# Moving the attention steps and the gathers of a fused attention and gated-FFN kernel, with a scratch table of two tiles instead of four

## The chip, the cores and the metric

The kernel runs on one core of a Trainium2 chip. The metric is the device time of one execution in microseconds. Engines: PE (TensorE), PEld (its weight loads), DVE (VectorE), ACT (ScalarE), POOL (GpSimd) and SP (SyncE, which only issues transfers here). The engines run side by side and meet at semaphores; each works through its own instructions in program order.

## The reference

Input x has 32 samples of 32 tokens of width 256. Four residual layers follow one another:

```python
x = x + attention(x, Wq, Wk, Wv, Wo, norms, k_blocks, v_blocks, table, lens)
x = x + einsum('bct,bcd->bdt', x, w1[cond])
x = x + einsum('bct,bcd->bdt', x, w2[subj]) + side[subj]
gate, up = lora(x, Wg, Ag, Bg, subj), lora(x, Wu, Au, Bu, subj)
x = x + lora(silu(gate) * up, Wd, Ad, Bd, subj)      # lora: x W + (x A[i]) B[i]
```

The attention is a paged one: the keys and values of the 32 tokens are normalised (keys also rotated) and written into cache blocks of 16 rows at the positions that the block table gives, and each token attends to the last 128 positions, 8 query heads over 4 key heads of 32. All is float32.

## The kernel before

**Groups and pairs.** The 32 samples make 8 groups `n` of 4 samples (128 token rows, one per partition) and 4 pairs `m` of two groups. The FFN runs over a pair (256 tokens), the attention over a group. Before them stands a start: block table, projections, q and k norms, places of the cache rows.

**Cache rows.** The old rows that a sample needs lie in at most 9 blocks of the cache. For a tile `t` of 8 samples POOL loads those blocks into `early` with two indirect transfers (`load_blocks(t)`, L620, one for keys and one for values; from t = 1 on it first waits until tile t - 1 has been scattered). SP then writes them, in 8 transfers of 144 KB in pieces of 128 bytes, as rows into the scratch table `table_rows` in DRAM (`scatter_rows(t)`, L533). The 1024 rows of the new tokens go there too (`new_rows`, L544). `prepare(n, r)` (L637) is called a gather here: it waits until tile n // 2 and the new rows stand in the table and until group n - 2 is done with the buffer (`o_psum`), and then issues five indirect transfers on POOL, four into `far[r]` and one into `near[r]`. There are two sets of these buffers, r = 0 and 1. The row numbers come from a constant (`own`, built from `TILE_AT`) and, for rows that the new tokens overwrite, from a computed number (L988 to L992).

**The order of the work is written out by hand.** Three lists of steps, `START_ORDER`, `FIRST_ORDER` and `LOOP_ORDER` (L124 to L147), are walked by POOL, ACT, DVE and PE, and each engine emits its own part of every step. Start handles the attention of groups 0 and 1 alone; first runs the FFN of pair 0 beside the attention of groups 2 and 3; the loop is run twice, for FFN 1 beside groups 4 and 5 and FFN 2 beside groups 6 and 7. The FFN of pair 3 follows alone. Since every engine is in order, the place of a step in the list is its place in each engine's queue.

**Steps of the attention** for a group, with suffix 0 or 1 for r: `kt` transposes the gathered keys on PE (L1342); `scores` multiplies them with q (PE L1363), DVE adds the mask and takes the maxima (L1066), ACT takes the exponentials (L775); `den` is DVE's reciprocal of the sums (L1078) and four multiplications on POOL (`normalise`, L655; L662 for the far part, L663 for the near part, each for two halves); `pt0` and `pt1` transpose the probabilities on PE (L1371, the near part L1377 in pt1), which wait for these multiplications; ACT copies the result of pt0 (L780), DVE that of pt1 (L1081, L1084); `pv` multiplies with the values (L1390, L1397) and ACT copies (L783); `wo` is the output projection (L1404), then DVE's addition to x (L1087, `x1`); `mix` applies both conditioned layers in one product (L1410), ACT adds the bias (L787); `xt` transposes x (L1418; it also waits until DVE has taken the maxima of the next group), `xf` splits it into a high part (ACT L790) and the rest (DVE L1090). `mask` is DVE's (L1045).

**Steps of the FFN.** Float32 products are made of three (high by high, low by high, high by low; `product`, L1421, the products at L1424). `gate f` and `up f` (f = 0 to 7) each make nine of them, `gate0` makes the first part of gate 0 to 2 at once, so that gate1 and gate2 have only three left. After `up f` ACT takes the tanh (L810), DVE makes `gs` and `hf` (L1102, L1105), ACT the high part of h (L800), DVE the rest (L1095). `gate f` waits from f = 3 on for hf of piece f - 3 (L1457). `down00` to `tail2` multiply with Wd and its adapter; `down_lora0` waits for all of h.

**Splitting weights.** In start and first, ("high", w), ("low", w) and ("split", w) split raw weights into a high part (ACT L796) and the rest (DVE L1165); ("use", w) is PE's wait for it.

**SP's queue** (L565 to L609): scatter 0, new rows, the small matrices, adapters and first halves of the weights, scatter 1, the second halves g1 and u1, scatter 2, then (after a wait for `mixer_psum`, which the product `compose(1)` gives) Wd, Ad, Bd, scatter 3, and the stores of the output.

Of the kernel before, what the change touches and what calls it, by code (L numbers as in the profile page):

```python
# [6 lines left out]
F32 = mybir.dt.float32  # L7
# [3 lines left out]
ALU = mybir.AluOpType  # L11
# [5 lines left out]
B, T, D = 32, 32, 256  # L17
# [3 lines left out]
BLOCK, WINDOW = 16, 128  # L21
NBLK = 257
CACHE_BLOCKS = 16 * NBLK
GB = P // T
# [4 lines left out]
OLD = 9  # L29
SLOTS = 11  # L30
WIDTH = SLOTS * BLOCK
BT = 8
NT = B // BT
# [9 lines left out]
TILE_ROWS = BK * BLOCK  # L43
TILE_AT = B * T + TILE_ROWS * np.arange(B // BT)
FF = 1024
# [30 lines left out]
def tables():  # L76
# [3 lines left out]
    def put(arr, where, name, v):  # L80
        lo, hi = where[name]
        arr[:, lo:hi] = v
# [30 lines left out]
    j, o = np.arange(WIDTH)[None, :] // BLOCK, np.arange(WIDTH)[None, :] % BLOCK  # L113
    put(c, C32, "own", (np.minimum(j, OLD - 1) * BT + s % BT) * BLOCK + o + TILE_AT[s // BT])
    return a, b, c
# [8 lines left out]
LOOP_ORDER = (  # L124
# [8 lines left out]
    [("mask", 0), ("kt", 0), ("scores", 0), ("mask", 1), ("kt", 1), ("den", 0), ("high", "a"), ("high", "g0"),  # L133
     ("scores", 1), ("first", 0), ("pt0", 0), ("prod", 0), ("pt1", 0), ("den", 1), ("gather", 0), ("load", 2), ("gather", 1),
     ("low", "a"), ("low", "g0"), ("pv", 0), ("pt0", 1), ("wo", 0), ("high", "b0"), ("pt1", 1), ("mix", 0), ("pv", 1),
# [8 lines left out]
     ("den", 1), ("gather", 0), ("load", 3), ("split", "ad"), "up7",  # L144
     ("use", "d0"), ("use", "d1"), "down00", ("xt", 0), ("xf", 0), "down01", ("split", "bd"), ("pt0", 1), "down10", ("pt1", 1),
     "down11", ("use", "ad"), "down_lora0", ("pv", 1), ("gather", 1), "down_lora1", ("wo", 1), "tail0", ("mix", 1), "tail1",
     ("xt", 1), ("use", "bd"), "tail2", ("xf", 1)])  # L147
# [14 lines left out]
def build(nc, x, table, lens, cond, subj, side, Wq, Wk, Wv, Wo, qs, ks, kb, vb, w1, w2,  # L162
          Wg, Wu, Wd, Ag, Bg, Au, Bu, Ad, Bd, c128, c96, c32, out):
    ctx = ExitStack()
    with ctx:
# [18 lines left out]

        table_rows = nc.dram_tensor("table_rows", (NEW_ROWS + NT * TILE_ROWS, KV), F32, kind="Internal").ap()
        mix_rows = nc.dram_tensor("mix_rows", (2, B, T * T), F32, kind="Internal").ap()
# [331 lines left out]
        def _(sp):  # L518
# [14 lines left out]
            def scatter_rows(t):  # L533

                for raw, come, out_sem, at in ((k_raw, k_in, k_out, 0), (v_raw, v_in, v_out, KH)):
                    sp.wait_ge(come, 16 * (t + 1))
                    for g in range(G):
                        lo = int(TILE_AT[t])
                        sp.dma_start(table_rows[lo:lo + TILE_ROWS, at + g * HD:at + (g + 1) * HD].rearrange(  # L539
                            "(p o) d -> p o d", o=BLOCK),  # L540
                            raw[:, g * BLOCK * HD:(g + 1) * BLOCK * HD].rearrange("p (o d) -> p o d", d=HD)
                        ).then_inc(out_sem[t], 16)

            def new_rows(half):  # L544

                sp.wait_ge(v_ready, 2 * half + 2)
                sp.wait_ge(k_ready, half + 1)
                lo = half * NEW_ROWS // 2
                sp.dma_start(table_rows[lo:lo + NEW_ROWS // 2, :].rearrange("(g p) c -> p g c", p=P),
                             new_kv[:, 4 * half:4 * half + 4, :]).then_inc(new_out, 16)  # L550
# [34 lines left out]
            gate_up("u1", Wu, 1, upper)  # L585
            scatter_rows(2)
            sp.wait_ge(mixer_psum, 2)
# [8 lines left out]
            sp.dma_start(bd_raw[:, :], Bd.rearrange("n r f -> (n r) f")).then_inc(w_in["bd"], 16)  # L596
            scatter_rows(3)

# [16 lines left out]
        def _(pool):  # L615
# [21 lines left out]
            def prepare(n, r):  # L637
# [6 lines left out]
                if t:  # L644
                    pool.wait_ge(o_psum, n - 1)
                seen = table_rows[0:NEW_ROWS + (t + 1) * TILE_ROWS, :]
                for s in range(GB):
# [196 lines left out]
        def _(dve):  # L844
# [144 lines left out]
            won, own = small("rows", B), c3("own")  # L989
            then(dve.scalar_tensor_tensor(moved_by[:, :], won, -1.0, own, ALU.add, ALU.subtract))  # L990
            then(dve.scalar_tensor_tensor(moved_by[:, :], won, 0.0, moved_by[:, :], ALU.is_gt, ALU.mult))
# [554 lines left out]
```

## Time and profile before

| What | Value |
|---|---|
| three runs, us | 248.65 (median), 248.05, 250.38 |
| the profiled execution, us | 248.65 |
| its span, first to last instruction, us | 246.4 |
| mean granted clock of PE | 0.965 of full |
| PE busy | 206.9 us, 84% |
| weight loads (beside PE) | 188.0 us, 76% |
| DVE, ACT, POOL busy | 57%, 43%, 32% |
| chain that ended last | PE 50%, DVE 19%, ACT 11%, POOL 7% |

The profile is of one execution. Times in its timelines count from the first instruction; the 2.25 us between span and device time lie around it. Stages in it: the start to 73.3 us, the first pair to 130.4, the two iterations of the loop to 172.8 and 215.1, the last FFN to the end.

### The profile page before, as it was taken

To read this page: it belongs to the slowest core of one execution; us is meant where nothing else is said; L and a number is where in the kernel's file an instruction comes from. 1 tells how busy PE (TensorE), PEld (TensorE's weight loads), DVE (VectorE), ACT (ScalarE), POOL (GpSimd) and SP (SyncE) were. 2 spreads that over 40 slices of the span, in tenths; PEclk is the share of its full clock that TensorE was granted. 3 is DMA by queue.
4 is the path that set the end of the run, shared out by engine and by line. 5 is a ranking of instruction groups with operands and counts; after the bars stand their busy time and mean duration, and the time that the engine had idled before them with its cause. 6 is when DMAs were issued, how large, how long until landed. Compare 5 with 4: busy or idle time off the path is not lost.

```text
span 246.4 us, 5099 instructions
## 1 busy us (share of the span) xinstructions
PE 206.9 (84%) x1995; PEld 188.0 (76%) x1995; DVE 141.6 (57%) x486; ACT 105.0 (43%) x290; POOL 79.1 (32%) x90
## 2 busy tenths in 40 slices
PE   2698769657759776989899999999999999899995
PEld 2576658546529666868788899888989988799994
DVE  5746879476555568557726764753665554336522
ACT  2144407598351294356421834632382372213310
POOL 3420027741677307002877400277240022000000
PEclk9999999977998995899999999999999999999999
DMA  5998899777977998700149870013300000000001
GB/s 166 262 178 112 160 181 274 242 174 117 181 245 166 200 131 208 88 0 3 39 117 192 160 138 6 0 45 106 109 0 4 0 3 0 22 23 3 0 3 43
DMA packets 64124, 25.25 MB, mean 102 GB/s; under 512 B 55780, under 2 KB 60836, under 8 KB 63524
## 3 DMA queue, kind: packets, MB, share of 16 engines
q1 hardware_dynamic: 60432, 14.07, 28.8%
q0 software_dynamic: 2944, 10.23, 16.5%
q10 hardware_dynamic: 724, 0.62, 0.8%
q8 instruction: 16, 0.26, 0.4%
q14 instruction: 8, 0.07, 0.1%
HBM read 17.83 MB, written 7.08 MB: 101 GB/s over the span
## 4 chain that ended last, share of the span: by engine, by line
PE 50%; DVE 19%; ACT 11%; POOL 7%; issue 5%; DMA 4%; SPq 3%; POOLq 1%; DVEq 0%
PE bank L1424 31%; ACT prob L775 6%; PE bank L1214 6%; DVE prob L1066 3%; DMA early<-in_kb,blk_i 3%; POOL far L648 3%; SPq L539 3%; POOL prob L662 2%; PE bank L1410 2%; PE bank L1390 2%; DVE gs L1102 2%; PE bank L1371 2%; DVE mask L1045 1%; PE bank L1203 1%; DVE low_raw L1112 1%
## 5 line engine op out<-in xcount | busy, mean ns | idle before, releaser
L662 POOL TENSOR_TENSOR prob<-prob,rden 128x512 f32<-128x512 f32 x16 | 18.0, 1126 | 82.3 <-DVE rden L1078 82.3
L1424 PE MATMUL bank<-xf_high,gu_high 128*128 128x256 f32 x128 | 39.4, 308 | 5.3 <-DVE gu_low L1165 4.3
L648 POOL DMA_INDIRECT far<-table_rows,place_i x32 | 31.2, 974 | 31.5 <-DVE place_i L1001 20.5
L775 ACT ACTIVATE prob<-prob,ntop,qscale 128x160 f32<-128x160 f32 x64 | 32.4, 509 | 15.7 <-DVE ntop L1072 15.7
L1424 PE MATMUL bank<-xf_high,gu_low 128*128 128x256 f32 x128 | 36.6, 286 | 0.0
L1424 PE MATMUL bank<-xf_low,gu_high 128*128 128x256 f32 x128 | 36.5, 285 | 0.0
L1424 PEld LDWEIGHTS bank<-xf_high,gu_high 128*128 128x128 f32 x128 | 24.8, 194 | 7.4 <-DVE gu_low L1165 4.5
L1102 DVE SCALAR_TENSOR_TENSOR gs<-th,bank 128x256 f32<-128x256 f32 x32 | 13.4, 418 | 24.4 <-ACT th L810 23.9
L810 ACT ACTIVATE th<-bank 128x256 f32<-128x256 f32 x32 | 11.9, 378 | 32.9 <-PE bank L1424 32.9
L1424 PEld LDWEIGHTS bank<-xf_low,gu_high 128*128 128x128 f32 x128 | 24.8, 194 | 0.1
L1424 PEld LDWEIGHTS bank<-xf_high,gu_low 128*128 128x128 f32 x128 | 24.7, 193 | 0.0
L1424 PE MATMUL bank<-d_high,h_high 128*128 128x256 f32 x64 | 19.9, 310 | 0.0
L1066 DVE CUSTOM_DVE_ANT_0 prob<-bank,mask 128x160 f32<-128x160 f32 x64 | 17.0, 320 | 4.8 <-PE bank L1363 4.8
L1424 PE MATMUL bank<-low_high,b_high 128*128 128x256 f32 x64 | 18.6, 291 | 0.1
L1424 PE MATMUL bank<-low_low,b_high 128*128 128x256 f32 x64 | 18.3, 286 | 0.0
L1424 PE MATMUL bank<-low_high,b_low 128*128 128x256 f32 x64 | 18.3, 286 | 0.0
L1424 PE MATMUL bank<-d_low,h_high 128*128 128x256 f32 x64 | 18.0, 281 | 0.0
L1424 PE MATMUL bank<-d_high,h_low 128*128 128x256 f32 x64 | 17.9, 280 | 0.0
L1363 PE MATMUL bank<-k_t,q_bd 64*128 64x160 f32 x128 | 12.0, 331 | 4.5 <-DVE k_t L1054 2.4
L800 ACT CAST h_high<-hf 128x256 fp32r<-128x256 f32 x32 | 12.8, 399 | 5.6 <-DVE hf L1105 5.4
L1214 PE MATMUL bank<-w_vkq,x_t 128*128 128x256 f32 x64 | 14.6, 384 | 0.0
L1363 PEld LDWEIGHTS bank<-k_t,q_bd 64*128 64x128 f32 x128 | 10.0, 204 | 5.8 <-DVE k_t L1054 2.6
(220 smaller groups left out, 524.5 us busy)
## 6 DMA issues: line engine op xcount, KB each, us to landing
table_rows<-early SPq DMA_DIRECT2D x32, 144.0 KB
table_rows<-far_probs SPq DMA_DIRECT2D x2, 512.0 KB, 4.0
gu_raw<-in_Wg SPq DMA_DIRECT2D x2, 512.0 KB, 5.1
gu_raw<-in_Wu SPq DMA_DIRECT2D x2, 512.0 KB, 6.1
d_raw<-in_Wd SPq DMA_DIRECT2D x2, 512.0 KB, 5.5
out<-xs SPq DMA_DIRECT2D x8, 128.0 KB, 2.1
xs<-in_x ACTq DMA_DIRECT2D x1, 512.0 KB, 4.6
xs<-in_x SPq DMA_DIRECT2D x1, 512.0 KB, 6.6
```

The lines of the kernel that those rows point to most:

```text
L539: sp.dma_start(table_rows[lo:lo + TILE_ROWS, at + g * HD:at + (g + 1) * HD].rearrange("(p o) d -> p o d", o=BLOCK), raw[:, g * BLOCK * HD: ...
L648: pool.indirect_dma_start(far[r][:, s, :], None, seen, bass.IndirectOffsetOnAxis(ap=far_i[:, GB * n + s:GB * n + s + 1], axis=0)).then_inc ...
L662: pool.tensor_tensor(v, v, over(scale, 2, P), ALU.mult).then_inc(prob_ready, 1)
L775: last = act.activation(v, v, ACT.Exp, bias=ntop[r][:, j:j + 1], scale=qscale[:, n, j:j + 1], accum_out=den[r][:, j:j + 1])
L800: act.copy(h_high[:, f, :], hf[f % 2][:, :]).then_inc(hhigh_ready, 1)
L810: act.activation(th[f % 3][:, :], FFN_BANKS[f % 3][:, 0:PAIR_TOK], ACT.Tanh, scale=0.5).then_inc(tanh_ready, 1)
L1066: last = dve.tensor_tensor_reduce(prob[twin(n)][:, j // 2, j % 2, :], b[(2, 0)[half] + j % 2][:, s * SPAN:(s + 1) * SPAN], mask[twin(n)][: ...
L1102: dve.scalar_tensor_tensor(gs[f % 2][:, :], th[f % 3][:, :], 1.0, b[:, 0:PAIR_TOK], ALU.add, ALU.mult).then_inc(gs_ready, 1)
L1214: last = pe.matmul(bank[dst][:, t * D:(t + 1) * D], x_t[:, k, 2 * i + t, :], w_vkq[:, k, cols], start=(k == 0), stop=(k == KD - 1))
L1363: last = pe.matmul(b[(2, 0)[half] + c][:, s * SPAN:(s + 1) * SPAN], q_bd[q, n, 2 * half + s, :, :, :].rearrange("p c h t -> p (c h t)"), k ...
L1371: last = pe.transpose(b[2 + half][:, j * P:(j + 1) * P], prob[twin(n)][:, 2 * half + j // 2, j % 2, 0:P], ident)
L1424: last = pe.matmul(dst, w[a], x[b], start=start and n == 0, stop=stop and n == 2)
```

## The change

The scratch table keeps two tiles of old rows instead of four, with the new rows between them: even tiles share one place, odd tiles the other. So tiles 2 and 3 can only be written once the gathers of pairs 0 and 1 have landed. SP gets that wait, and both scatters move behind the loads of Wd, Ad and Bd. In all three lists the gathers move: gather 1 of the start ahead of load 2; in first and loop gather 0 (with load 3 in first) from behind den 1 to a place behind pv 0 or mix 0. To release the buffer sooner, pt0, pt1, pv0, wo0 and mix0 stand one piece of the FFN or more earlier; xt0 and xf0 stand ahead of down00.

```diff
-TILE_AT = B * T + TILE_ROWS * np.arange(B // BT)
+TILE_AT = np.array([0, TILE_ROWS + B * T])
...
-    put(c, C32, "own", (np.minimum(j, OLD - 1) * BT + s % BT) * BLOCK + o + TILE_AT[s // BT])
+    put(c, C32, "own", (np.minimum(j, OLD - 1) * BT + s % BT) * BLOCK + o + TILE_AT[s // BT % 2])
...
 LOOP_ORDER = (
-    [("kt", 0), "lora", "adapt", ("scores", 0), ("mask", 1), "gate0", ("den", 0), "up0", "gate1", "up1", "gate2", "up2",
-     ("pt0", 0), "gate3", ("pt1", 0), "up3", ("pv", 0), "gate4", ("wo", 0), "up4", ("mix", 0), "gate5", "up5", ("kt", 1),
-     "gate6", "up6", ("scores", 1), ("mask", 2), "gate7", ("den", 1), ("gather", 0), "up7", "down00", ("xt", 0), ("xf", 0),
-     "down01", ("pt0", 1), "down10", ("pt1", 1), "down11", "down_lora0", ("pv", 1), ("gather", 1),
+    [("kt", 0), "lora", "adapt", ("scores", 0), ("mask", 1), "gate0", ("den", 0), "up0", "gate1", "up1",
+     ("pt0", 0), "gate2", ("pt1", 0), "up2", "gate3", ("pv", 0), ("gather", 0), "up3",
+     ("wo", 0), "gate4", ("mix", 0), "up4", "gate5", "up5", ("kt", 1),
+     "gate6", "up6", ("scores", 1), ("mask", 2), "gate7", ("den", 1), "up7", ("xt", 0), ("xf", 0), "down00", "down01", ("pt0", 1),
+     "down10", ("pt1", 1), "down11", "down_lora0", ("pv", 1), ("gather", 1),
      "down_lora1", ("wo", 1), "tail0", ("mix", 1), "tail1", ("xt", 1), "tail2", ("xf", 1)])
...
 START_ORDER = (
...
-     ("scores", 1), ("first", 0), ("pt0", 0), ("prod", 0), ("pt1", 0), ("den", 1), ("gather", 0), ("load", 2), ("gather", 1),
+     ("scores", 1), ("first", 0), ("pt0", 0), ("prod", 0), ("pt1", 0), ("den", 1), ("gather", 0), ("gather", 1), ("load", 2),
...
 FIRST_ORDER = (
...
-     ("kt", 0), ("prod", 1), ("scores", 0), ("mask", 1), "gate1", "up1", ("den", 0), "gate2", "up2", ("split", "g1"), "gate3",
-     ("split", "u1"), "up3", ("use", "g1"), "gate4", ("pt0", 0), ("use", "u1"), "up4", ("pt1", 0), ("split", "d0"), "gate5",
-     ("pv", 0), "up5", ("wo", 0), ("split", "d1"), ("mix", 0), ("kt", 1), "gate6", "up6", ("scores", 1), ("mask", 2), "gate7",
-     ("den", 1), ("gather", 0), ("load", 3), ("split", "ad"), "up7",
-     ("use", "d0"), ("use", "d1"), "down00", ("xt", 0), ("xf", 0), "down01", ("split", "bd"), ("pt0", 1), "down10", ("pt1", 1),
-     "down11", ("use", "ad"), "down_lora0", ("pv", 1), ("gather", 1), "down_lora1", ("wo", 1), "tail0", ("mix", 1), "tail1",
+     ("kt", 0), ("prod", 1), ("scores", 0), ("mask", 1), "gate1", "up1", ("den", 0), "gate2",
+     "up2", ("pt0", 0), ("pt1", 0), ("split", "g1"), "gate3", ("pv", 0), ("split", "u1"), "up3", ("wo", 0), ("use", "g1"), "gate4", ("mix", 0),
+     ("gather", 0), ("load", 3), ("use", "u1"), "up4", ("split", "d0"), "gate5", "up5", ("kt", 1), ("split", "d1"),
+     "gate6", "up6", ("scores", 1), ("mask", 2), "gate7", ("den", 1), ("split", "ad"), "up7", ("xt", 0), ("xf", 0),
+     ("use", "d0"), ("use", "d1"), "down00", "down01", ("split", "bd"), ("pt0", 1), "down10", ("pt1", 1), "down11",
+     ("use", "ad"), "down_lora0", ("pv", 1), ("gather", 1), "down_lora1", ("wo", 1), "tail0", ("mix", 1), "tail1",
      ("xt", 1), ("use", "bd"), "tail2", ("xf", 1)])
...
-        table_rows = nc.dram_tensor("table_rows", (NEW_ROWS + NT * TILE_ROWS, KV), F32, kind="Internal").ap()
+        table_rows = nc.dram_tensor("table_rows", (2 * TILE_ROWS + NEW_ROWS, KV), F32, kind="Internal").ap()
...
-                        lo = int(TILE_AT[t])
+                        lo = int(TILE_AT[t % 2])
...
-                lo = half * NEW_ROWS // 2
+                lo = TILE_ROWS + half * NEW_ROWS // 2
...
             gate_up("u1", Wu, 1, upper)
-            scatter_rows(2)
             sp.wait_ge(mixer_psum, 2)
...
             sp.dma_start(bd_raw[:, :], Bd.rearrange("n r f -> (n r) f")).then_inc(w_in["bd"], 16)
-            scatter_rows(3)
+            for t in range(2, NT):
+                for r in R:
+                    sp.wait_ge(kv_in[r], 16 * (GB + 1) * 2)
+                scatter_rows(t)
...
-                seen = table_rows[0:NEW_ROWS + (t + 1) * TILE_ROWS, :]
+                seen = table_rows if t % 2 else table_rows[0:TILE_ROWS + NEW_ROWS, :]
...
-            then(dve.scalar_tensor_tensor(moved_by[:, :], won, -1.0, own, ALU.add, ALU.subtract))
+            then(dve.scalar_tensor_tensor(moved_by[:, :], won, float(TILE_ROWS - 1), own, ALU.add, ALU.subtract))
```

## Rows read from the trace of the kernel before

**Rows 1.** Busy time by stage: stretch, length, PE, PEld, DVE, ACT, POOL (counts), clock, DMA, GB/s.

```profile
88.30:100.40 12.10, 7.84 (x47) 7.64 (x46) 7.46 (x16) 6.90 (x21) 4.89 (x4) 0.72 0.92 162
100.40:107.60 7.20, 5.48 (x97) 4.57 (x95) 5.74 (x11) 3.40 (x7) 0.00 (x0) 1.00 0.41 53
130.42:172.75 42.33, 40.66 (x440) 37.83 (x440) 23.94 (x90) 18.91 (x61) 17.50 (x21) 1.00 0.43 87
142.62:153.24 10.62, 10.62 (x141) 10.01 (x140) 5.52 (x15) 3.27 (x9) 0.00 (x0) 1.00 0.43 79
```

**Rows 2.** Timeline of PE from 138.4 us: start, length, engine, line, operation, count, idle before.

```profile
138.42 0.28 PE L1424 MATMUL bank<-low_high,b_high 128*128 128x256 f32 x1
138.78 0.28 PE L1424 MATMUL bank<-xf_high,gu_high 128*128 128x256 f32 x1
139.85 0.60 PE L1371 MATMUL bank<-k,prob 128*128 128x128 f32 x4
140.87 0.39 PE L1424 MATMUL bank<-xf_high,gu_high 128*128 128x256 f32 x1 [0.43 <-DVE hf L1105]
```

**Rows 3.** Timeline of POOL: the multiplications ahead of pt0 and pt1, both loop iterations.

```profile
138.14 1.03 POOL L662 TENSOR_TENSOR prob<-prob,rden 128x512 f32<-128x512 f32 x1 [3.04 <-DVE rden L1078]
139.93 1.04 POOL L662 TENSOR_TENSOR prob<-prob,rden 128x512 f32<-128x512 f32 x1 [0.40 <-DVE rden L1078]
180.36 1.04 POOL L662 TENSOR_TENSOR prob<-prob,rden 128x512 f32<-128x512 f32 x1 [5.77 <-DVE rden L1078]
```

**Rows 4.** Timeline of DVE: the addition that mix0 waits for.

```profile
147.03 0.42 DVE L1087 TENSOR_TENSOR xs<-bank,xs 128x256 f32<-128x256 f32 x1 [1.43 <-PE bank L1404]
```

**Rows 5.** Timelines of DVE and PE in the second half of the loop.

```profile
157.09 0.08 DVE L1066 DVE_READ_ACCUMULATOR2_ANT top<- 128x1 f32 x1
159.81 0.66 PE L1371 MATMUL bank<-k,prob 128*128 128x128 f32 x4 [0.54 <-POOL prob L662]
160.22 0.36 PE L1424 MATMUL bank<-d_high,h_high 128*128 128x256 f32 x1
```

**Rows 6.** Timelines of PE, POOL and DVE in the first pair.

```profile
94.81 0.58 PE L1424 MATMUL bank<-xf_high,gu_high 128*128 128x256 f32 x1 [4.26 <-DVE gu_low L1165]
92.10 1.04 POOL L662 TENSOR_TENSOR prob<-prob,rden 128x512 f32<-128x512 f32 x1 [9.01 <-DVE rden L1078]
93.64 2.01 POOL L662 TENSOR_TENSOR prob<-prob,rden 128x512 f32<-128x512 f32 x1
111.56 0.32 DVE L1066 CUSTOM_DVE_ANT_0 prob<-bank,mask 128x160 f32<-128x160 f32 x1
```

**Rows 7.** Timeline of SP: transfers issued, merged by line.

```profile
55.15 8.61 SPq L539 DMA_DIRECT2D table_rows<-early  x8
80.98 10.34 SPq L539 DMA_DIRECT2D table_rows<-early  x8
91.37 1.63 SPq L589 DMA_DIRECT2D d_raw<-in_Wd  x2
101.31 0.58 SPq L596 DMA_DIRECT2D bd_raw<-in_Bd  x1
```

**Rows 8.** Timeline of PE: the wait that shows where compose(1) ended.

```profile
84.03 1.36 PE L1363 MATMUL bank<-k_t,q_bd 64*128 64x160 f32 x16 [0.87 <-ACT mixer L829]
```

**Rows 9.** Timeline of POOL: gathers, loads and the multiplications between them.

```profile
67.58 0.99 POOL L648 DMA_INDIRECT far<-table_rows,place_i  x1 [2.19 <-issue]
115.38 1.04 POOL L662 TENSOR_TENSOR prob<-prob,rden 128x512 f32<-128x512 f32 x1 [18.39 <-DVE rden L1078]
119.82 0.98 POOL L648 DMA_INDIRECT far<-table_rows,place_i  x1 [0.15 <-issue]
128.65 0.96 POOL L648 DMA_INDIRECT far<-table_rows,place_i  x1 [0.30 <-issue]
```

**Rows 10.** Timeline of PE: transposes of the gathered rows, second pair.

```profile
129.41 0.60 PE L1342 MATMUL bank<-k,far 128*128 128x128 f32 x4
```

**Rows 11.** Timeline of PE: first product after the waits of the start.

```profile
73.28 0.55 PE L1424 MATMUL bank<-xf_high,a_high 128*128 128x256 f32 x1 [1.01 <-DVE xf_low L1090]
```

## The prediction, made before the changed kernel was run

> **What bounds the kernel now.** The page's busy times come first: PE works 84% of the span, DVE, ACT and POOL under 60% (the table above). A mean over stages with different limits says little, so the stage table is next. In the loop PE is the bound: of 42.33 us it works 40.66, and from 142.62 to 153.24 it has no gap at all [rows 1]. The second iteration repeats the first 42.2 us later [rows 3]. The first pair is different: from 88.30 to 100.40 PE works 7.84 of 12.10 us, at a granted clock of 0.72, and from 100.40 to 107.60 it works 5.48 of 7.20 [rows 1]; there the chain runs through DVE and ACT. Last come the timelines around each moved step. So a wait that the change puts on PE in the loop is paid in full, one in the first pair only if DVE's chain is late too.
>
> **The loop, first half.** This is where the price is certain. The reorder puts pt0 ahead of gate2 and pt1 ahead of up2; it adds no work. Everything up to up1 stays, on every engine, so POOL's multiplications stay where they are: they end at 139.17 and 140.97 [rows 3]. PE finishes up1 at 138.42 and gate2's last three products at 138.78 [rows 2].
> Now: gate2, up2, then pt0 at 139.85 with its probabilities ready, and one wait of 0.43 before gate3 (for the first hf) [rows 2].
> After: PE is at pt0 at 138.42 and waits until 139.24 (0.07 after POOL's end, as in the second half: 159.81): **0.82**. pt0 takes 0.41 until the next instruction (159.81 to 160.22) [rows 5], gate2's part 0.36 (138.42 to 138.78) [rows 2] and some 0.04 of changing over, so PE is at pt1 at 140.05 and waits until 141.03: **0.98**. gate3 then comes so late that its 0.43 is gone. Net 0.82 + 0.98 - 0.43 = **1.37 us**, and as PE has no gap behind it until 153.24 nothing gives it back. POOL's start of 180.36 is the same place in the second iteration [rows 3]. Two iterations: **+2.7**, bounds +2.0 (each of the four waits 0.2 shorter) and +3.8 (each 0.25 longer; ends of matmuls are modelled).
> wo0 now follows up3 directly. Before, DVE's addition waited 1.43 us for wo0's product [rows 4]; now three DVE pieces of up3 (0.42 each, like this row) stand ahead of it, so that mix0 waits about 0.1. Two iterations: **+0.2**, bounds 0 and +0.8.
>
> **The loop, second half.** xt0 comes before down00. It waits for the last maximum of the next scores, 157.17 [rows 5], while PE ends up7 at about 156.75: 0.4 of waiting. But pt0 behind it waits 0.54 for POOL anyway [rows 5], and that wait shrinks by as much. Cover gone, it would cost 0.4. Value **0**, bounds 0 and +0.6 in all. xf0 and h_high 7 change places on ACT and DVE; down_lora0, which needs the latter, is over 3 us away.
>
> **gather 0 earlier.** It is issued about 17 us sooner on POOL, which is idle there. But kt0 found its rows landed: it starts at 129.41 without a wait [rows 10]. Nothing to gain: **0**; -0.3 at most. The smaller scratch table, the changed constants and the argument for the indirect transfers leave counts and sizes as they are: 0.
>
> **The first pair.** PE ends up2 at 88.3 (now it goes on with gate3 and up3 to 90.5) and waits for POOL's first multiplication, 92.10 + 1.04 = 93.14 [rows 6]; pt0 and pt1 go into the hole that is now the wait of 4.26 for the split g1 [rows 6]. In exchange gate3, up3 and the split go behind them. Followed step by step over the three engines, with the durations that the same pieces have now (an estimate, good to some 1 us):
> DVE: pt1's copies to 96.6, split g1 to 97.8, a wait for split u1's high part, which ACT does behind pv0's copy, to 101.3, then up3 and the addition to 103.0. PE: gate3 from 95.8 at the low clock, pv0 97.7, up3, wo0, gate4, a wait, mix0 at 103.0, up4, gate5, up5, kt1 at 106.6. DVE's string of up4, split d0, up5, split d1 and up6 then reaches the next maxima at 111.4, against 111.56 now [rows 6]. So **0**, bounds -1.0 (a shorter stretch at the low clock) and +2.0 (a longer one, or each handover 0.2 later).
> POOL's second multiplication took 2.01 us instead of 1.04 while DVE made gu_low [rows 6, 3]. The Trainium skill (SBUF — State Buffer, Who interferes with whom) has it that a DVE instruction with two SBUF inputs blocks a GpSimd one that reads SBUF. By that rule the multiplication takes 1.04 after the change, since the split now stands behind pt1, which needs it; by the row as it stands it takes 2.01, and this part 1.0 more. On the length of the row the trace agrees.
>
> **SP and POOL in the first pair.** POOL now issues gather 1 (5 transfers at 8.83 / 7 = 1.26 us each, 6.3 us [rows 9]) before load 2, which so lands near 81.0 + 6.3 = 87.3 [rows 7]. That is covered: SP first issues Wd, Ad and Bd (91.37 to 101.89 now, 10.5 us [rows 7]), from 83.1, where compose(1) ends (84.03 less the wait of 0.87 [rows 8]), and is at the scatter at 93.6. The added wait for kv_in is met by then; behind it on SP stand only the two scatters and the stores. Scatter: 93.6 + 10.34 = 104.0 [rows 7]; its landing adds 3.8 (the earlier one ended its issue at 63.76, and the gather that waits for it began at 67.58 [rows 7, 9]): 107.8. In POOL's queue gather 0 and load 3 now stand ahead of the multiplications of den 1, seven transfers, 119.82 to 128.65 = 8.8 us [rows 9]: 116.6, against 115.38 now [rows 9]. pt0 is 1.2 later, the near part less, since down10 lies between. Value **+0.3**; bounds 0 (Ad's issue quicker with no scatter ahead of it) and +2.5. Load 3 and the last scatter come earlier than now and gate nothing.
>
> **Sum.** 2.7 + 0.2 + 0 + 0 + 0.3 = 3.2. The profiled execution took 248.65 (span 246.4 and 2.25 around it), which is also the median: 248.65 + 3.2 = **251.9 us**. A measurement of this kernel tells about 1% from no change, 2.5 us.
>
> **Rivals.**
> *The clock falls in the loop too.* Between 138.4 and 141.8 PE would wait twice. For it: after the waits that end at 73.28, the last of them 1.01 long, a product takes 0.55 us that takes 0.39 at 140.87 [rows 11, 2]; and the stretch around the wait of 4.26 had a mean of 0.72, so of its 12.1 us some 6.8 at 1.2 GHz [rows 6, 1]. Against: no wait of the loop is over 1 us, and dense work lies around them. A low stretch of 2.6 to 5.6 us full of products loses half of itself, 1.3 to 2.8 in each iteration: 254.5 to 257.5. Chance 0.13. The Trainium skill (TensorE: Matmul & The Clock Gate, What's actually happening) says that the low clock is the default and steady activity lifts it; by it waits in a row can bring the low level back, which is this rival's time, and where they don't the sum stays 251.9.
> *POOL becomes the gate of the first pair.* Scatter or gathers late; den 1 starts at 118 or later and its pt0, pt1 and pv1 with it: +2.5 in place of +0.3: 254.1. For it: gather and load stand in one queue ahead of work PE waits for. Against: over 8 us of PE work between mix0 and pt0. Chance 0.07.
> *The first pair gives back more than the loop takes; not slower.* pt0 and pt1 fill the 4.26 hole, the clock stays up, and the waits of 1.7 before 107.60 [rows 1] go. Gain: those 1.7, the transposes (0.6 each as their rows give it, twice at the low clock, so 2.0) and 0.8 of clock, 4.5: 251.9 - 4.5 = 247.4. It decides at the maxima of the next scores: begin they before 109, this holds. Against: DVE's splits are the chain, and it now idles 2.4 us before pt1's copies. Chance 0.08.
> *The order on PE matters little.* If its queue hides half of the two waits and nothing else moves: 249.0 to 250.5. Chance 0.12.
> The forecast, 250.5 to 253.7, has 0.60. The range of 249.2 to 255.2 takes in the bounds of the loop and of POOL; it leaves out the third rival and the upper part of the first, some 0.16. Faster by over 1% 0.05 (half of the third rival and a little more), within 1% 0.28 (the rest of it, the fourth, and 0.13 of the forecast below 251.1), slower by over 1% 0.67.
>
> **What would show it.** Right: in both iterations PE waits about 0.8 and 1.0 for POOL's L662 before the transposes of L1371, and the iteration takes 43.7 to 44.0 us instead of 42.3; the gather of the first pair starts near 108; the longest wait of the first pair is before pt0, and the maxima of its second scores begin within 1 us of 111.4. Wrong: iterations of 42.3, a granted clock under 1.00 in them, or den 1's multiplication after 118. The products behind the last iteration stay as they are.

## The result, and the profile after

| | before | after |
|---|---|---|
| median, us | 248.53 | 257.48 (257.09 to 263.29) |
| ratio | | 1.0326 [1.0276, 1.0378] |
| span of the profiled execution, us | 246.4 | 255.2 |
| start, to the first product of the pair | 73.28 | 73.84 |
| first pair | 57.14 | 62.28 |
| iterations of the loop | 42.33, 42.30 | 43.90, 43.83 |
| last FFN | 31.35 | 31.35 |

The change costs 8.95 us; 251.9 was forecast, with a range up to 255.2. The span grows by 8.8: start +0.56, first pair **+5.14**, loop 1.57 + 1.53 = **+3.1**, last FFN 0. Some executions have a start that is about 3.6 us longer (three of the profiles below, whose pairs begin near 77); medians count them, ratios leave them out, so stage lengths of the profiles are compared beside the ratios.

One more thing differs between profiles: the clock at which the pair begins. Its first product takes 0.55 us before [rows 11] and 0.36 after, 73.84 us into the span. From the pair's first product to POOL's first multiplication of den 0, which covers the same steps in all these kernels, it is 18.82 us before (92.10 - 73.28) and 18.88 in experiment 1, which begin low, and 17.66 after (91.50 - 73.84) and 17.60 in experiment 4, which begin high. So the high clock is worth some 1.2 us there, and pairs are compared fairly only when they begin alike.

The page of the profile after, parts 1, 4 and 5 (line numbers are 3 higher than before from L600 on; the scatter is L540):

```profile
PE 209.8 (82%) x1995; PEld 190.1 (75%) x1995; DVE 142.6 (56%) x486; ACT 105.2 (41%) x290; POOL 76.8 (30%) x90
...
PE 44%; DVE 14%; issue 12%; POOL 11%; SPq 7%; ACT 6%; DMA 5%; POOLq 1%; ACTq 0%; DVEq 0%
...
L651 POOL DMA_INDIRECT far<-table_rows,place_i x32 | 31.7, 991 | 63.2 <-issue 26.4
```

No engine works much more than before. What grew stands in the chain: 12% instead of 5% in which it sees no engine at work ("issue"), POOL 11% instead of 7%, and SP's queue 7% instead of 3%. The stage table after (columns as in [rows 1]), with one stretch of the pair on its own:

```profile
73.84:136.12 62.28, 48.73 (x458) 44.59 (x458) 35.48 (x102) 25.34 (x69) 25.33 (x28) 0.89 0.69 136
113.00:126.00 13.00, 7.80 (x47) 7.42 (x46) 9.11 (x24) 7.21 (x23) 8.59 (x10) 0.76 0.57 144
136.12:180.02 43.90, 41.32 (x441) 37.97 (x441) 23.74 (x90) 19.00 (x61) 15.35 (x19) 1.00 0.13 38
180.02:223.85 43.83, 40.56 (x435) 37.39 (x436) 22.50 (x85) 18.73 (x60) 6.04 (x9) 1.00 0.04 12
```

In the pair the clock is 0.89 and from 113 to 126 PE makes 47 products at a clock of 0.76. In the loop the clock is 1.00: the loss there is waiting and order alone. The timeline of SP after, merged by line:

```profile
82.58 0.92 SPq L589 DMA_DIRECT2D d_raw<-in_Wd  x2
83.54 13.64 SPq L594 DMA_DIRECT2D ad_raw<-in_Ad  x8
97.92 9.12 SPq L540 DMA_DIRECT2D table_rows<-early  x8
```

Scatter 2 begins at 97.92 (93.6 was forecast), because the eight issues of Ad take 13.64 us. Its own eight issues end at 107.04. The timeline of POOL after, load 2, the multiplications, gather 0, load 3 and the first multiplication of den 1:

```profile
81.32 0.97 POOL L627 DMA_INDIRECT early<-in_kb,blk_i  x1 [0.30 <-issue]
82.59 0.96 POOL L627 DMA_INDIRECT early<-in_vb,blk_i  x1 [0.30 <-issue]
91.50 1.03 POOL L665 TENSOR_TENSOR prob<-prob,rden 128x512 f32<-128x512 f32 x1 [7.94 <-DVE rden L1081]
...
93.03 1.03 POOL L665 TENSOR_TENSOR prob<-prob,rden 128x512 f32<-128x512 f32 x1
...
110.93 0.99 POOL L651 DMA_INDIRECT far<-table_rows,place_i  x1 [16.51 <-issue]
...
118.72 1.45 POOL L627 DMA_INDIRECT early<-in_vb,blk_i  x1 [0.30 <-issue]
120.18 1.06 POOL L665 TENSOR_TENSOR prob<-prob,rden 128x512 f32<-128x512 f32 x1
```

POOL stands 16.51 us in front of a gather whose rows are not yet in the table, and issues seven transfers from 110.93 to 120.18. The multiplication behind them has no idle time in brackets: POOL's own queue is what it waits for, not DVE as in [rows 9] (its reciprocal ran at 115.28). The timeline of PE after:

```profile
92.58 1.12 PE L1374 MATMUL bank<-k,prob 128*128 128x128 f32 x4 [4.76 <-POOL prob L665]
...
114.12 0.41 PE L1421 MATMUL bank<-k,xs 128*128 128x128 f32 x2 [0.56 <-DVE top L1069]
...
121.29 1.12 PE L1374 MATMUL bank<-k,prob 128*128 128x128 f32 x4 [4.63 <-POOL prob L665]
...
123.06 0.41 PE L1427 MATMUL bank<-d_low,h_high 128*128 128x256 f32 x1
...
144.01 0.28 PE L1427 MATMUL bank<-low_high,b_low 128*128 128x256 f32 x1
144.93 0.66 PE L1374 MATMUL bank<-k,prob 128*128 128x128 f32 x4 [0.64 <-POOL prob L665]
...
145.66 0.28 PE L1427 MATMUL bank<-low_high,b_low 128*128 128x256 f32 x1
146.72 0.66 PE L1374 MATMUL bank<-k,prob 128*128 128x128 f32 x4 [0.78 <-POOL prob L665]
...
153.59 0.28 PE L1427 MATMUL bank<-low_high,b_low 128*128 128x256 f32 x1
154.00 0.70 PE L1413 MATMUL bank<-xs,mixer 128*128 128x256 f32 x2
...
164.62 0.41 PE L1421 MATMUL bank<-k,xs 128*128 128x128 f32 x2 [0.38 <-DVE top L1069]
167.12 0.66 PE L1374 MATMUL bank<-k,prob 128*128 128x128 f32 x4
```

The wait at 121.29 was 0.52 before:

```profile
116.48 0.66 PE L1371 MATMUL bank<-k,prob 128*128 128x128 f32 x4 [0.52 <-POOL prob L662]
```

A product behind it takes 0.41 instead of 0.28. In the loop stand the two new waits. The tool counts them, 0.64 and 0.78, from the modelled end of the last product (0.28 long), though products follow one another every 0.12. Counted from where pt0 and pt1 could have started, 0.12 behind the starts at 144.01 and 145.66, they are 0.80 and 0.94. In the same way mix0 at 154.00 waits 0.29, which the tool does not show. The chain of waits after, between 82 and 128, shows two of Ad's issues and then a long stretch in which it sees no engine at work:

```profile
84.51 4.35 SPq L594
...
88.90 4.16 SPq L594
...
94.42 15.74 issue
```

### The profile page after: what moved, and what is told of

It is laid out like the page before. It is cut to its first block, busy times and chain, and to the rows that moved or that the text cites. A ratio compares the mean times of both kernels' runs of the same rounds, so it can differ in the third digit from the quotient of the medians.

```text
span 255.2 us, 5101 instructions
## 1 busy us (share of the span) xinstructions
PE 209.8 (82%) x1995; PEld 190.1 (75%) x1995; DVE 142.6 (56%) x486; ACT 105.2 (41%) x290; POOL 76.8 (30%) x90
## 4 chain that ended last, share of the span: by engine, by line
PE 44%; DVE 14%; issue 12%; POOL 11%; SPq 7%; ACT 6%; DMA 5%; POOLq 1%; ACTq 0%; DVEq 0%
PE bank L1427 27%; PE bank L1217 6%; POOL far L651 5%; SPq L594 4%; POOL prob L665 4%; DMA early<-in_kb,blk_i 3%; SPq L540 3%; ACT prob L778 2%; DVE prob L1069 2%; PE bank L1374 2%; PE bank L1413 2%; DVE mask L1048 1%; PE bank L1393 1%; PE bank L1206 1%; DVE low_raw L1115 1%
## 5 line engine op out<-in xcount | busy, mean ns | idle before, releaser
L665 POOL TENSOR_TENSOR prob<-prob,rden 128x512 f32<-128x512 f32 x16 | 17.1, 1066 | 61.6 <-DVE rden L1081 61.5
L1374 PE MATMUL bank<-k,prob 128*128 128x128 f32 x64 | 13.1, 340 | 14.7 <-POOL prob L665 14.7
L1374 PEld LDWEIGHTS bank<-k,prob 128*128 128x128 f32 x64 | 8.9, 171 | 17.5 <-POOL prob L665 17.4
L1427 PE MATMUL bank<-d_high,h_high 128*128 128x256 f32 x64 | 20.6, 322 | 0.0
L1427 PE MATMUL bank<-d_low,h_high 128*128 128x256 f32 x64 | 18.7, 292 | 0.0
L1427 PE MATMUL bank<-d_high,h_low 128*128 128x256 f32 x64 | 18.5, 289 | 0.0
L1098 DVE TENSOR_TENSOR h_low<-hf,h_high 128x256 fp32r<-128x256 f32 x32 | 16.1, 504 | 0.1
```

What stands on the lines that cost most here:

```text
L665: pool.tensor_tensor(v, v, over(scale, 2, P), ALU.mult).then_inc(prob_ready, 1)
L1098: dve.tensor_tensor(h_low[:, f, :], hf[f % 2][:, :], h_high[:, f, :].bitcast(F32), ALU.subtract).then_inc(h_ready, 1)
L1374: last = pe.transpose(b[2 + half][:, j * P:(j + 1) * P], prob[twin(n)][:, 2 * half + j // 2, j % 2, 0:P], ident)
L1427: last = pe.matmul(dst, w[a], x[b], start=start and n == 0, stop=stop and n == 2)
```

## The experiments

Two losses were to be explained, the pair's and the loop's. The main theory for the pair: den 1 stands in POOL's queue behind transfers that wait for a late scatter. The rivals: the pair's own new order, SP's order as such, or contention.

**1. Gather 0 and load 3 behind den 1** (changed kernel, first list).

```diff
-("mix", 0), ("gather", 0), ("load", 3), ("use", "u1"), ...
-("den", 1), ("split", "ad"), "up7"
+("mix", 0), ("use", "u1"), ...
+("den", 1), ("gather", 0), ("load", 3), ("split", "ad"), "up7"
```

> The changed kernel, but in the first pair gather 0 and load 3 stand behind den 1 again, as they did before. Theory A (the first pair lost 5.7 us because den 1's multiplications stand in POOL's queue behind a gather that waits for scatter 2): they start near 115.4 instead of 120.18, the first pair ends at 130.4 to 131.2 instead of 136.12, the iterations stay at 43.9 and 43.8, and the time falls by about 5.3 to some 252. Theory B (the pair lost its time to its own new order on PE, and the low clock with it): the pair ends within 1 us of 136.1 and the time stays near 257. A gather that is now too late for kt0 would show as a wait before L1345 at 129 to 131.

Measured: 252.49 us, 1.0109 [1.0009, 1.0209]; pair 73.43 to 131.53 = 58.10 from a low clock, iterations 43.87 and 43.87. The timeline of POOL in it:

```profile
116.31 1.04 POOL L665 TENSOR_TENSOR prob<-prob,rden 128x512 f32<-128x512 f32 x1 [21.07 <-DVE rden L1081]
```

The multiplication waits for DVE again, though Ad's issue still takes 12.83 us and the scatter still begins at 98.42. So the place in POOL's queue is necessary for the loss. Against the pair before, which also began low, 0.96 us are left; they belong to the pair's own new order.

**2. The loop's list of before in the changed kernel** (only gather 0 stays behind pv 0).

```diff
-"up1", ("pt0", 0), "gate2", ("pt1", 0), "up2", "gate3", ("pv", 0), ("gather", 0), ...
+"up1", "gate2", "up2", ("pt0", 0), "gate3", ("pt1", 0), "up3", ("pv", 0), ("gather", 0), ...
...
-"up7", ("xt", 0), ("xf", 0), "down00", "down01"
+"up7", "down00", ("xt", 0), ("xf", 0), "down01"
```

> The changed kernel with the loop's list of before, save that gather 0 stays right behind pv 0 (so pt0, pt1, pv0, wo0, mix0 and xt0, xf0 stand where they stood). Theory A (pt0 and pt1 ahead of gate2 and up2 cost 1.4 to 1.6 us in each of two iterations): iterations of 42.3 instead of 43.9 and 43.8, the first pair still 62.3 us long, time 3.1 less, 254.2. Theory C (the early gather on POOL slows the loop): iterations stay near 43.9.

The stage table of it, pair and first iteration:

```profile
73.77:136.13 62.36, 48.68 (x457) 44.52 (x457) 35.49 (x102) 25.33 (x69) 25.55 (x28) 0.89 0.68 136
136.13:178.41 42.28, 40.64 (x440) 37.82 (x440) 23.91 (x90) 18.92 (x61) 15.40 (x19) 1.00 0.14 39
```

The pair is that of the changed kernel, the iteration that of before. So the 3.1 us of the loop are the order on PE; neither the gather's new place nor the smaller table costs anything there. The ratio, 1.0317 [1.0186, 1.0447], rests on few runs and does not separate this kernel from the changed one; the span (252.0 against 255.2) does.

**3. Scatter 2 ahead of Wd on SP**, waiting for the gathers of pair 0 alone.

```diff
             gate_up("u1", Wu, 1, upper)
+            for r in R:
+                sp.wait_ge(kv_in[r], 16 * (GB + 1))
+            scatter_rows(2)
...
-            for t in range(2, NT):
+            for t in range(3, NT):
```

> The changed kernel, but scatter 2 stands ahead of Wd, Ad and Bd again; it waits for the gathers of pair 0 alone, scatter 3 keeps its wait. Theory A (late scatter, then gather, then den 1): scatter 2 starts when load 2 has landed, near 88 to 90, its rows stand in the table by 102 to 104, gather 0 starts by 104 and den 1 is not held up: multiplications near 115.4, time about 252, although their place in POOL's queue is unchanged. Theory D (any gather and load ahead of den 1 hold it up by their own 9 us, wherever the scatter is): den 1 starts after 117 and the time stays above 255. Wd, which now lands near 105, may cost up to 1 us at split d0.

Measured: 252.18 us, 1.013 [1.009, 1.0171]; pair 74.90 to 132.93 = 58.03, from a low clock. The timeline of SP in it:

```profile
88.89 8.36 SPq L540 DMA_DIRECT2D table_rows<-early  x8
97.29 1.63 SPq L592 DMA_DIRECT2D d_raw<-in_Wd  x2
98.97 8.15 SPq L597 DMA_DIRECT2D ad_raw<-in_Ad  x8
```

Ad, issued later, takes 8.15 us; the gather begins at 102.28 and den 1's multiplication, at 117.79, waits for DVE. Gather and load stay ahead of den 1 here: it is the lateness of the scatter together with the queue that costs, neither alone.

**4. Load 2 ahead of gather 1 in the start.**

```diff
-("gather", 0), ("gather", 1), ("load", 2)
+("gather", 0), ("load", 2), ("gather", 1)
```

> The changed kernel with load 2 ahead of gather 1 in the start, as before. It asks why SP took 13.6 us to issue Ad where it took 8.2. Theory E (the rings of SP were full because load 2 and gather 1 moved their data just then): load 2 has landed near 83, Ad's issue takes 6 to 9 us, scatter 2 starts near 92, gather 0 near 105.5 and the multiplications of den 1 at 115.4 to 116, time 252 to 253. Theory F (Ad's issue is slow behind Wd whatever else runs): Ad's issue stays over 12 us, den 1 near 120, time near 257.

Measured: 253.41 us, 1.0174 [1.0048, 1.03]; pair 73.79 to 130.55 = 56.76, from the high clock. The timeline of SP in it:

```profile
83.44 8.93 SPq L594 DMA_DIRECT2D ad_raw<-in_Ad  x8
93.10 9.03 SPq L540 DMA_DIRECT2D table_rows<-early  x8
```

and of POOL:

```profile
106.01 0.97 POOL L651 DMA_INDIRECT far<-table_rows,place_i  x1 [11.69 <-issue]
...
115.41 1.03 POOL L665 TENSOR_TENSOR prob<-prob,rden 128x512 f32<-128x512 f32 x1 [0.23 <-DVE rden L1081]
```

One exchange of two steps of the start takes 4.7 us from Ad's issue, and scatter and gather come 4.8 and 4.9 earlier. This was not what the prediction had thought of: the view of line L594 says it shortest. After:

```profile
L594 SPq DMA_DIRECT2D ad_raw<-in_Ad x8: 578/784/4722, 83.5 to 96.3; - x8
DMA to landing us min/median/max: 2.5/3.0/10.1
```

With load 2 first (the columns are the shortest, median and longest issue in ns):

```profile
L594 SPq DMA_DIRECT2D ad_raw<-in_Ad x8: 506/583/4131, 83.4 to 91.8; - x8
DMA to landing us min/median/max: 2.4/2.7/6.0
```

Ad goes out in pieces of 64 KB. After, two single issues hold SP for over 4 us (84.51 and 88.90 in the chain above); with load 2 first one still does, 4.13. After, load 2 was issued at 81.32 and 82.59 and its two transfers need 6.7 and 11.1 us to land, until 92.4 at least, so its data move beside Ad's issue. With load 2 first they need 7.1 and 8.0 us from 73.28 and 74.57, and have landed by 82.6, ahead of Ad. That load 2's place makes Ad's issue long is shown by this edit. It puts gather 1 behind load 2 as well, but that brings gather 1 closer to Ad, whose issue is then the shorter one. How data in flight hold an issue on SP is not shown.

The Trainium skill (DMA: Bandwidth & Descriptors, Queues, rings and completion order) states that each DMA engine takes the queues it has work for in turn, packet by packet. The longer landing of Ad after, 10.1 us at most against 6.0, agrees in direction; no run here shows the packets.

**5. Only scatter 2's place, in the kernel before** (behind Bd, with nothing else changed).

> The kernel before with one edit: scatter 2 stands behind Wd, Ad and Bd on SP; POOL's order, PE's order and the table of four tiles stay. Theory A (a late scatter costs only through a gather that stands ahead of den 1): scatter 2 starts near 93, has landed by 106, long before gather 0 is reached at 119.8; first pair 57.1 us long as before, time 0 to +0.3. Theory G (the late scatter itself, or its 9216 small writes beside the first pair, costs): the pair is 1 us or more longer.

Measured: 248.18 us, 0.9981 [0.9954, 1.0008]; pair 57.06, iterations 42.36 and 42.29. Scatter 2 begins 97.34 - 77.27 = 20.1 us into the pair (7.7 before) and no engine waits for it, since the gather that needs it stands behind den 1. SP's order costs nothing without POOL's.

**6. Only pt0 and pt1 of the loop's first half moved, in the kernel before.**

```diff
-"gate2", "up2", ("pt0", 0), "gate3", ("pt1", 0), "up3"
+("pt0", 0), "gate2", ("pt1", 0), "up2", "gate3", "up3"
```

> The kernel before with one edit in the loop's list: pt0 of r 0 ahead of gate2 and pt1 ahead of up2; pv0, wo0, mix0, xt0, the gathers and SP's order stay. Theory A (these two places are the loop's whole loss): PE waits 0.7 to 0.8 and 0.9 to 1.0 us for the multiplications, the 0.43 before gate3 goes, and each iteration takes 43.7 instead of 42.3; time +2.7. Theory H (pv0, wo0, mix0 or xt0 carry part of it): iterations of 43.0 or less.

Measured: 252.43 us, 1.0085 [1.0026, 1.0145]; iterations 43.54 and 43.48. The timeline of PE in it:

```profile
140.99 0.66 PE L1371 MATMUL bank<-k,prob 128*128 128x128 f32 x4 [0.66 <-POOL prob L662]
142.78 0.66 PE L1371 MATMUL bank<-k,prob 128*128 128x128 f32 x4 [0.79 <-POOL prob L662]
```

The two transposes carry 1.2 of the 1.55 us per iteration. No run separates the remaining 0.35, but the trace after places it. PE has done the same work when it starts the product behind kt1, 20.52 us into the iteration before (150.94), 22.12 after (158.24) and 21.70 here (153.87). Behind that point nothing is added: 1.60 later there, 1.57 at the end of the iteration. So the rest lies between pt1 and kt1, and 0.29 of it is mix0's wait (154.00 above) for DVE's addition, which runs from 153.53 to 153.95 behind DVE's pieces of up3.

**7. Load 2 first and the loop's list of before together**, in the changed kernel; the small table, SP's order and the pair's list stay.

> The changed kernel with both repairs and all that the small table needs: load 2 ahead of gather 1 in the start, and the loop's list of before with gather 0 right behind pv 0. Theory A says that nothing of the loss is left: first pair 56.5 to 57.2 us, iterations of 42.3, time within 0.5 of the kernel before, 248.5. If something else of the change cost time (table, constants, early gathers), it is left over here.

Measured: 249.74 us, 1.0051 [1.001, 1.0093]; span 246.5 against 246.4, pair 56.94, iterations 42.29 and 42.28. That the span shows no loss is luck: this pair began at the high clock (a first product of 0.36), the one before at the low one. Like for like, from the first multiplication of den 0 to its end, the pair takes 39.19 us (91.39 to 130.58) against 38.32 before (92.10 to 130.42). So the two repairs take away all of the loop's loss and POOL's, and the pair's own order goes on costing some 0.9 us, which fits the 0.5% of the ratio.

**8. Half the dose: only load 3 behind den 1**, gather 0 ahead of it.

```diff
-("mix", 0), ("gather", 0), ("load", 3), ("use", "u1"), ...
-("den", 1), ("split", "ad"), "up7"
+("mix", 0), ("gather", 0), ("use", "u1"), ...
+("den", 1), ("load", 3), ("split", "ad"), "up7"
```

> The changed kernel with only the two load transfers (load 3) behind den 1 in the first pair; the five gather transfers stay ahead of den 1, and SP's order is untouched. It is the middle dose between the changed kernel (seven transfers ahead of den 1, first multiplication 120.18, pair 62.28 us) and the run with both behind (116.31, pair 58.10). Theory A (POOL's queue is the gate, each transfer ahead of the multiplications costs what it takes): the gather still begins near 110.9, so the first multiplication of den 1 begins at 110.9 + 5 x about 1.26 = 117.2 to 118.0 instead of 120.18, the wait of PE before it shrinks from 4.6 by the same 2.2 to 3.0 us, and the pair takes 59.3 to 60.3 us; time 2.0 to 3.0 us under that of the changed kernel, 254.5 to 255.5. Theory B (it is the two loads that disturb the scatter or the bus, not their place in the queue): pair at 58.1, no more than in the run with both behind. Theory C (a POOL wait in front, not the transfers, is all): pair stays at 62 us. Iterations 43.8 in all cases.

Measured: 256.12 us (251.82 to 257.47), too few executions for a ratio; pair 77.03 to 135.57 = 58.54 from a low clock, iterations 43.82. Timelines of POOL and PE in it:

```profile
120.96 1.05 POOL L665 TENSOR_TENSOR prob<-prob,rden 128x512 f32<-128x512 f32 x1
...
122.06 0.66 PE L1374 MATMUL bank<-k,prob 128*128 128x128 f32 x4 [1.03 <-POOL prob L665]
122.48 0.36 PE L1427 MATMUL bank<-d_high,h_high 128*128 128x256 f32 x1
122.68 0.28 PE L1427 MATMUL bank<-d_low,h_high 128*128 128x256 f32 x1
```

The multiplication has no idle time in brackets, so POOL's queue is again what it waits for: the place of the five gather transfers still costs, and theory B fails. From the gather's first transfer (114.92) to the multiplication it is 6.04 us, against 9.25 after (110.93 to 120.18): the two load transfers are worth the 3.2 between them.

The pair, though, is 0.8 us shorter than theory A's lowest number, 59.3, and PE's wait is 1.03, less than the 1.6 to 2.4 that follow from the expected numbers. Beside experiment 1, which also began low, pt0 starts 45.03 instead of 43.98 us into the pair, 1.05 later, and the pair is 0.44 longer. The products behind the wait keep their 0.28. So the price is not linear: a small lateness costs less than itself, a wait of 4.63 also a stretch at the low clock.

**9. A version from what was learnt, on the kernel before:** pt0 and pt1 of the second halves one step later, where PE waited 0.54 for POOL [rows 5], and in the pair pt0 into the hole of 4.26 [rows 6].

```diff
-"down01", ("pt0", 1), "down10", ("pt1", 1), "down11"
+"down01", "down10", ("pt0", 1), "down11", ("pt1", 1)
...
-("use", "g1"), "gate4", ("pt0", 0), ("use", "u1")
+("pt0", 0), ("use", "g1"), "gate4", ("use", "u1")
```

> The kernel before with the transposes moved the other way: in the second half of first pair and loop pt0 of r 1 behind down10 and pt1 behind down11, and in the first pair pt0 of r 0 from behind gate4 to just ahead of the wait for split g1, where PE stands idle for 4.3 us. If a transpose costs what it waits for POOL: the waits of 0.54 and 0.18 in each iteration go and iterations take 41.6 to 41.9, the first pair loses 0.5 to 1.5, time 1.5 to 2.5 less, 246 to 247. If the copies behind the transposes then hold up pv 1: iterations stay at 42.3.

Measured: 247.28 us, 0.9954 [0.9927, 0.9982]; span 244.1, pair 56.48, iterations 41.44 and 41.33. The iterations are a little better than expected; the ratio is worth 1.1 us, less than the 1.5 to 2.5 expected, and the profile 2.3.

**10. The same two moves in the second halves, on experiment 7's kernel.**

> The version that keeps the small table (load 2 ahead of gather 1 in the start, the loop's list of before with gather 0 behind pv 0) and adds the moves that made the kernel before faster: in the second half of the pair and of both iterations pt0 stands behind down10 and pt1 behind down11. Theory A (PE's wait for POOL before pt0 is all that is left there, and the moves take it away whatever the table): iterations 41.3 to 41.6 instead of 42.28, pair no longer than 56.9, span 244.3 to 245.2, time 0.992 to 0.998 of the kernel before. Theory B (with the small table the multiplications come later, so the wait is not covered): iterations still near 41.4 but the pair at 57 or more, time 1.00. Theory C: the later pv 1 delays the release of gather 1's buffer and the next kt0 waits: iterations at 42.0 or more.

Measured: 246.95 us, **0.9924** [0.989, 0.9958]. Its iterations in the stage table:

```profile
134.00:175.35 41.35, 40.43 (x441) 37.84 (x441) 23.91 (x90) 18.91 (x61) 15.40 (x19) 1.00 0.17 46
175.35:216.66 41.31, 39.85 (x436) 37.29 (x436) 22.66 (x85) 18.66 (x60) 6.05 (x9) 1.00 0.04 13
```

Each iteration is 0.95 us under the one of experiment 7. The pair took 57.05, 0.15 more than expected, from a low clock (a first product of 0.45, the next ones 0.41). So the smaller table can be had without a loss; this version is faster than both kernels.

## Why the prediction was right in the loop and wrong in the pair

**The loop, first half: right in its mechanism, with two sizes off that nearly cancel.** Forecast were iterations of 43.7 to 44.0, measured 43.90 and 43.83, against 42.33 [rows 1]. The waits stand where they were placed and have the forecast size: counted from starts, as the prediction counted, 0.80 and 0.94 in the first iteration, where it had 0.82 and 0.98 [rows 2, 3]. The 0.43 that it took off is the tool's, counted from the modelled end of a product; from starts that wait is 0.61 (139.85 to 140.87 is 1.02, and pt0 needs 0.41) [rows 2]. So the transposes should have been 1.19, not 1.37, and experiment 6 measured 1.2. The term for wo0 and mix0 had 0.1 per iteration where 0.35 came, because mix0 waits 0.3 for DVE. That 1.47 came so near to 1.57 and 1.53 is in part luck.

**The loop, second half: right.** xt0 waits 0.38 for the maxima (0.4 was forecast) and pt0 behind it, at 167.12, does not wait at all, where it waited 0.54 [rows 5]: nothing is lost.

**gather 0 earlier and the table: right for the loop**, worth nothing there (experiment 2).

**The first pair's own order: 1.0 too low.** Experiment 1, where POOL gates nothing, takes 58.10 against 57.14, and both begin with a product of 0.55 us at the low clock [rows 11]: +0.96 where 0 was forecast, inside the bounds of -1.0 and +2.0. The maxima were forecast at 111.4 and began at 111.70, but in an execution that began at the high clock. Like for like they begin 39.05 us into the pair in experiment 1 (112.48), 0.8 later than the 38.28 before. The Trainium skill's rule (SBUF — State Buffer, Who interferes with whom) agrees: the second multiplication takes 1.03 us, not 2.01 [rows 6], now that gu_low is not made beside it.

**SP and POOL in the first pair: this step failed, on a size.** Value +0.3, bounds up to +2.5; what it cost is some 5.5. The chain was described as it ran, and the number that broke it was Ad's issue. The prediction took the 10.5 us of Wd, Ad and Bd from rows in which load 2 was being scattered from 80.98 on, 10 us ahead of Wd [rows 7], and allowed only for a quicker Ad. Against the forecast the terms are: SP at the scatter 97.92 instead of 93.6 (+4.3), its issue 9.12 instead of 10.34 (-1.2), landing 3.9 instead of 3.8 (+0.1), seven transfers 9.25 instead of 8.8 (+0.4): the multiplication at 120.18 instead of 116.6 (+3.6). Load 2's later place had been asked only whether it lands in time, not what its data do to SP's transfers. It was to land near 87.3 and landed at 92.4 or later.

Then the price of lateness was too low as well. The changed kernel and experiment 4 both begin their pair at the high clock: pt0 starts 121.29 - 73.84 = 47.45 and 116.50 - 73.79 = 42.71 us into it, 4.74 apart. The rest of the pair takes 14.83 and 14.05, 0.78 more, since PE runs at the low clock behind the wait; in all 5.52. The prediction turned 1.2 us of lateness into +0.3 without a row for it. Experiment 8 has 0.44 for 1.05, so that was near for a small lateness and far off for the one that came.

The pair's +5.14 in the profiles is smaller than these 5.52 and 0.96 together, because the pair after began at the high clock and the one before at the low one; that difference between experiments 4 and 1 is 1.34. The three numbers close on 5.14 by construction and are no further evidence.

**The range.** Its upper end of 255.2 takes in the upper bounds of the transposes and of POOL, but not those of the pair's own order (+2.0), of wo0 and mix0 (+0.8) and of the second half (+0.6). With all of them at their upper ends the prediction's own terms reach 258.4, above the 257.48 that came, although POOL's bound of 2.5 was itself too small.

**The rivals.** "POOL becomes the gate of the first pair" was what happened, and its point of decision held (den 1 at 118 or later; it was 120.18). It had a chance of 0.07 and a price of 2.5 where 5.5 was due: the 8 us of PE's work set against it are no cover when the gather begins only at 110.93 and seven transfers of 9.25 us follow. The low clock in the loop did not come, 1.00 in both iterations. It came in the pair, for about 5.2 us; the 2.6 to 5.6 that this rival had for such a stretch stood without a row. The Trainium skill (TensorE: Matmul & The Clock Gate, What's actually happening) has the low clock as the default that steady activity lifts; the 0.50 behind the 4.63 us wait agrees. The third rival needed maxima before 109, and the fourth waits half as long in the loop; neither came.

## What to carry to other kernels

A transfer that waits for another engine should not be queued ahead of compute in an in-order queue, unless its data are sure to be there: price such a step by the latest time its data can land, not by the likely one. When indirect loads move, look at whose transfers are issued in the next 10 us, and give their issue time an upper bound as well. A wait that an engine shows in every iteration (0.54 before pt0, 0.18 before pt1) is cheap to take: both one step later gave 0.95 us per iteration. Count waits on one basis, from start to start or from the tool's modelled ends, and never mix the two in one sum. And before two profiles are subtracted, see that the stage begins at the same clock in both.

## What the runs showed of the hardware

SP's issue of the same eight transfers of 64 KB took 12.8 to 13.6 us in the four kernels where load 2 stands right ahead of them (after, experiments 1, 2 and 8), and 7.1 to 8.9 us in the other eight. An indirect transfer mostly occupies POOL for 0.94 to 1.46 us, and the next begins 0.3 later. Behind a wait of 4.63 us PE ran at half clock (0.50 from 121.29 to 126.5), behind one of 1.03 in experiment 8 it ran at 1.00. Kernels whose instructions are the same up to the first pair began it at either level: a first product of 0.36 us after and in experiment 2, of 0.55 in experiments 1 and 8. The level alone is worth some 1.2 to 1.3 us; what decides it stays open.
